# A recurrent layer on eight cores: keys unscaled with their turns cast to int32, low key weights on GpSimd, 16 warming products, and the feed-forward's first half ahead of the value sums in block 3

## The chip, the cores and the metric

The kernel runs on the 8 cores of one Trainium2 chip; each core computes one of the 8 sequences of the batch, with no traffic between cores. The time is device microseconds (us) of the slowest core. Engines are named as in the profile: PE is TensorE, DVE is VectorE, ACT is ScalarE, POOL is GpSimd, SP issues the loads and stores.

## The reference

Per sequence `x` has 512 positions of 128 features. With 16 heads of 64 channels (1024 channels in all):

```python
xn = layernorm(x)
k = exp(1j * 10 * (xn @ Wk));  v = xn @ Wv
rot = exp(1j * t * freqs)
pos   = real(cumsum(v * rot) * conj(rot)) / sqrt(t + 1)
assoc = real(cumsum(v * conj(shift(k, 1))) * k) / sqrt(t + 1)
s = (pos * gate[:, 0] + assoc * gate[:, 1]) @ Wo
# ternary weights: sign(w) where |w| > half the mean of |w|; rows divided by their rms before each
h = gelu(rmsnorm(xn) @ ternary(w_up).T)
g = silu(rmsnorm(h) @ ternary(w_down).T)
out = x + s * g
```

## The kernel before

The 1024 channels are worked in 8 blocks of 128 (`CB`), the loop variable is `c` in all engines; the text calls them block 0 to block 7. Every engine has a program of its own, written out by hand in the order in which it runs, and engines meet at semaphores (`wait_ge`, `then_inc`); no scheduler reorders anything. So an instruction that waits holds back everything behind it on its engine.

**Start.** PE begins with `warm_up(WARMERS)`, products of zeros that nobody reads. DVE computes the layernorm `xn`, PE transposes it, ACT rounds the transposed input to a high part `xnT[0]`, and DVE subtracts to get the low part `xnT[1]`. Weights are split in high and low parts in the same way: `k_high`/`v_high` on ACT, `k_low` on DVE, `v_low` on POOL, in pieces for block 0, blocks 1 to 3 and blocks 4 to 7 (`PIECES`).

**Keys.** `keys(c)` on PE is three products (high by high, high by low, low by high) into `ps_k`. The key weights are multiplied by `TURNS` (10 over two pi) when they are split, so `ps_k` holds turns. `whole(c)` on ACT adds 1.5 * 2^23 to it, which rounds to whole turns; `fraction(c)` on DVE takes them off; `key_trig(c)` on ACT makes cosine and sine. There is one `ps_k`, so `keys(c + 1)` waits for `fraction(c)`.

**Association path.** `values(c)` on PE fills `ps_v`; DVE does `bind_even`, `bind_odd`, `scan_assoc`, `sum_odd`; POOL does `probe_assoc`, `sum_probed`; PE does `project_assoc`. `values(c + 1)` waits for `bind_odd(c)`.

**Position path.** `value_sums(c)` on PE fills `ps_pd`; ACT scales half of it (`outer_scaled`); DVE does `chunk_weights`, `bind_pos`, `scan_pos`; POOL does `turn_back` and `y_sum`; PE does `project_parts`, which needs the weights `w_part` of `part_weights` on ACT. `POSITION_AT` says in which block which position step runs: steps 3 and 4 in block 3, 5 in block 4, 6 and 7 in block 5. There is one `ps_pd`, so the next `value_sums` waits for `chunk_weights`.

**Feed-forward.** `magnitudes` and `sign` on ACT, a product with `ones`, `threshold` and `ternary` on DVE make the ternary weights; `up(r)` on PE and `hidden(r)` on ACT (gelu, after a table load) for four groups of rows with two banks, so `up(2)` needs `hidden(0)` and `up(3)` needs `hidden(1)`; then `h_back`, `copy_h`, `squares` in blocks 4 and 5, and `down` in block 5.

**Tail.** After `bind_odd(6)` PE runs `values(7)`, the last projections, the lag products, and the sum of all parts into the output; DVE multiplies by the gate and adds `x`; SP stores.

## Time and profile before

| what | value |
|---|---|
| median of 3 runs | 82.98 us (82.42 to 83.07) |
| the profiled execution, its own time | 83.27 us |
| its span (first to last instruction, core 4, the slowest) | 81.5 us |
| spans of cores 0 to 7 | 80.7, 80.2, 81.3, 80.9, 81.5, 81.2, 79.5, 80.5 us |
| mean granted TensorE clock of cores 4 and 6 | 0.958 and 0.977 |
| busy share on core 4: PE, DVE, ACT, POOL | 81%, 78%, 68%, 73% |

1.77 us of the profiled execution lie outside the span. No engine is busy all the time and none is far behind the others, so the busy shares alone do not say what an edit is worth. The timelines do: they give each instruction's start and length, and in brackets the idle time before it with what ended it. All rows below are of core 4 unless their line says otherwise.

### The profile page before, as it was taken

How to read it: one execution, taken by the hardware profiler on the slowest of the kernel's cores; microseconds unless marked ns; L12 is line 12 of the kernel's file. 1: busy time of each engine (PE TensorE's matmuls, PEld its weight loads, DVE VectorE, ACT ScalarE, POOL GpSimd, SP SyncE). 2: the span in 40 equal slices, each digit the busy share in tenths (PEclk: the TensorE clock that was granted, in tenths of full speed). 3: DMA queues.
4: the chain of work that ended last, by engine and by line, in shares of the span. 5: the costliest groups of instructions: out<-in, count | busy, mean ns of one | idle time of the engine just before them, and what ended most of it. 6: DMA issues, size and time to landing. Idle time of an engine off the chain costs nothing.

```text
span 81.5 us, 1165 instructions; the slowest of 8 cores (79.5 to 81.5 us)
## 1 busy us (share of the span) xinstructions
PE 66.2 (81%) x321; PEld 47.5 (58%) x321; DVE 63.9 (78%) x142; ACT 55.1 (68%) x137; POOL 59.2 (73%) x66
## 2 busy tenths in 40 slices
PE   3999889489995990899472998979868999999920
PEld 1333467247661760748421884759727987999910
DVE  2299088899999989997998899895929799993160
ACT  4314279479994799993892449998899997690000
POOL 6748345996999789979926999899489789990000
PEclk9999999999999999957999579999999999999999
DMA  1368999400000000000000000000000000000003
GB/s 17 120 115 277 225 230 300 140 0 0 0 4 0 0 0 4 8 0 0 0 0 0 0 0 4 0 0 0 0 0 8 0 4 0 0 0 0 0 26 103
DMA packets 4166, 3.23 MB, mean 40 GB/s; under 512 B 320, under 2 KB 3392, under 8 KB 4160
## 3 DMA queue, kind: packets, MB, share of 16 engines
q1 hardware_dynamic: 4016, 3.15, 14.7%
q8 instruction: 2, 0.03, 0.2%
q14 instruction: 4, 0.03, 0.1%
q10 hardware_dynamic: 144, 0.02, 0.1%
HBM read 2.90 MB, written 0.26 MB: 39 GB/s over the span
## 4 chain that ended last, share of the span: by engine, by line
PE 41%; DVE 30%; ACT 16%; issue 8%; DVEq 1%; ACTq 0%
PE psum L673 10%; PE psum L682 10%; PE psum L703 8%; DVE assoc L368 4%; DVE turn_r L321 4%; DVE psum L361 4%; PE psum L709 3%; ACT w_part L563 3%; ACT h L579 3%; DVE assoc L353 3%; DVE assoc L372 3%; PE psum L768 2%; PE psum L762 2%; PE psum L727 2%; ACT outer L556 2%
## 5 line engine op out<-in xcount | busy, mean ns | idle before, releaser
L262 POOL TENSOR_TENSOR assoc<-assoc,trig 128x1024 f32<-128x1024 f32 x7 | 16.6, 2372 | 6.1 <-DVE assoc L372 6.1
L703 PEld LDWEIGHTS psum<-y,w_part 128*128 128x128 f32 x64 | 10.0, 227 | 3.5 <-issue 2.5
L250 POOL TENSOR_TENSOR turned<-pos_s,rot 128x512 f32<-128x512 f32 x8 | 10.7, 1336 | 0.9 <-DVE pos_s L347 0.8
L703 PE MATMUL psum<-y,w_part 128*128 128x128 f32 x64 | 10.0, 311 | 0.6 <-ACT w_part L563 0.6
L368 DVE TENSOR_TENSOR_SCAN assoc<-psum,assoc 128x255 f32<-128x255 f32 x16 | 10.1, 670 | 0.0
L563 ACT ACTIVATE w_part<-wo,coef 128x128 f32<-128x128 f32 x32 | 10.1, 395 | 0.0
L268 POOL TENSOR_TENSOR assoc<-assoc 128x512 f32<-128x512 f32 x7 | 9.4, 1336 | 0.5
L673 PE MATMUL psum<-warm_pe 128*128 128x512 bf16 x24 | 8.2, 521 | 1.2 <-DVE warm_pe L426 1.2
L331 DVE SCALAR_TENSOR_TENSOR psum<-psum,rot,outer 128x128 f32<-128x128 f32 x16 | 4.9, 354 | 3.2 <-ACT outer L556 2.2
L682 PE MATMUL psum<-xpd_hi,wv_hi 128*128 128x512 f32 x8 | 4.6, 575 | 3.5 <-DVE psum L331 3.1
L682 PE MATMUL psum<-xnT_hi,wv_hi 128*128 128x512 f32 x8 | 3.8, 479 | 4.3 <-DVE psum L361 4.2
L709 PE MATMUL psum<-assoc,wo 128*128 128x512 f32 x12 | 7.0, 670 | 0.0
L556 ACT ACTIVATE outer<-psum,rot 128x128 f32<-128x128 f32 x16 | 4.9, 363 | 2.6 <-PE psum L682 2.6
L321 DVE SCALAR_TENSOR_TENSOR turn_r<-turn_m,psum 128x512 f32<-128x512 f32 x8 | 5.4, 678 | 1.3 <-ACT turn_m L540 1.3
L673 PEld LDWEIGHTS psum<-warm_pe 128*128 128x128 bf16 x24 | 3.0, 128 | 5.9 <-issue 3.8
L361 DVE SCALAR_TENSOR_TENSOR psum<-psum,par,trig 128x512 f32<-128x512 f32 x8 | 6.0, 753 | 0.4
L353 DVE SCALAR_TENSOR_TENSOR assoc<-psum,par,trig 128x510 f32<-128x510 f32 x8 | 5.9, 740 | 0.5 <-ACT trig L550 0.5
L243 POOL TENSOR_TENSOR w_lag<-wo,coef 128x1536 f32<-128x1536 f32 x2 | 5.5, 2766 | 1.0 <-DVE coef L399 1.0
L540 ACT ACTIVATE turn_m<-psum 128x512 f32<-128x512 f32 x8 | 4.7, 583 | 2.1 <-PE psum L682 2.1
L372 DVE TENSOR_TENSOR assoc<-psum,assoc 128x512 f32<-128x512 f32 x8 | 5.5, 690 | 0.2
L716 PE MATMUL psum<-w_lag,wvt 128*128 128x384 f32 x16 | 5.5, 485 | 0.0
L547 ACT ACTIVATE trig<-turn_r 128x512 f32<-128x512 f32 x7 | 4.4, 624 | 1.4 <-DVE turn_r L321 1.4
(134 smaller groups left out, 172.0 us busy)
## 6 DMA issues: line engine op xcount, KB each, us to landing
wk_in<-w_k_dram SPq DMA_DIRECT2D x2, 256.0 KB, 6.0
wv_in<-w_v_dram SPq DMA_DIRECT2D x2, 256.0 KB, 5.5
wo<-w_o_dram SPq DMA_DIRECT2D x1, 512.0 KB, 7.1
wvt<-w_v_t_dram SPq DMA_DIRECT2D x1, 512.0 KB, 8.3
xt<-x_dram SPq DMA_DIRECT2D x1, 256.0 KB, 2.8
wu_in<-w_up_t_dram SPq DMA_DIRECT2D x1, 256.0 KB, 7.0
wd_in<-w_down_t_dram SPq DMA_DIRECT2D x1, 256.0 KB, 7.3
out_dram<-res SPq DMA_DIRECT2D x2, 128.0 KB, 2.3
```

The costliest lines, as they stand in the source:

```text
L250: nc.gpsimd.tensor_tensor(turned[:, :, :, :], pos_s[:, c % 2, :, :].unsqueeze(2).broadcast_to((P, 2, 2, NL)), chunk_rotors(c).unsqueeze(1) ...
L262: nc.gpsimd.tensor_tensor(rows, rows, trig[:, c % NT, :, :], ALU.mult).then_inc(s_aprobe, 1)
L268: nc.gpsimd.tensor_tensor(rows[:, COS, :], rows[:, COS, :], rows[:, SIN, :], ALU.add).then_inc(s_asummed, 1)
L321: nc.vector.scalar_tensor_tensor(turn_r[:, c % 2, :], turn_m[:, c % 2, :], ROUND, ps_k, ALU.subtract, ALU.subtract).then_inc(s_r, 1)
L353: nc.vector.scalar_tensor_tensor(assoc[:, c % NP, :, EVEN, 1:L], ps_v[:, 1:L].unsqueeze(1).broadcast_to((P, 2, L - 1)), gate_assoc[:, c:c ...
L361: nc.vector.scalar_tensor_tensor(ps_assoc, ps_v[:, L:T].unsqueeze(1).broadcast_to((P, 2, L)), gate_assoc[:, c:c + 1], trig[:, c % NT, :, 0 ...
L368: nc.vector.tensor_tensor_scan(row, ps_assoc[:, j, 0:L - 1], row, 0.0, ALU.add, ALU.add).then_inc(s_ascan, 1)
L563: nc.scalar.mul(w_part[:, c, n, :], wo[:, c, :], coef[:, c, n:n + 1]).then_inc(s_wpart, 1)
L673: nc.tensor.matmul(ps_k, warm_pe[:, 0:P], warm_pe[:, :], start=True, stop=True)
L682: last = nc.tensor.matmul(out, w[w_part][:, c * P:(c + 1) * P], data[x_part][:, :], start=(n == 0), stop=(n == 2))
L703: last = nc.tensor.matmul(ps_parts[:, n * NL:(n + 1) * NL], w_part[:, c, n, :], y[:, c % NY, n // 2, :], start=(c == 0 and n == 0), stop=( ...
L709: nc.tensor.matmul(ps_proj, wo[:, c, :], assoc[:, c % NP, COS, :, :].rearrange("p e l -> p (e l)"), start=(c == 0), stop=(c == CB - 3), sk ...
```

## The change

Four edits. (1) The key weights are split unscaled; `whole` multiplies by `TURNS` and casts to int32 in one ACT instruction, and `fraction` multiplies and subtracts the integer; the sign of the fraction turns, and with it the sine's scale. (2) The three `k_low` pieces go from DVE to POOL: piece 0 within `input_rms`, piece 1 behind it, piece 2 where `v_low(2)` was, and `v_low(2)` one block later. (3) `WARMERS` is 16 where it was 24. (4) In block 3 `up(0)` and `up(1)` run ahead of `project_parts` and `value_sums`, `up(2)` and `up(3)` between the sums; in every block `project_parts` runs ahead of the later `value_sums`; on ACT the gelus go ahead of `outer_scaled`, and `part_weights(3)` and `(4)` run at the start of block 2's extras; the product that sums the magnitudes moves ahead of `project_parts`.

```diff
-WARMERS = 24
+WARMERS = 16
...
+            def k_low(n):
+                pool.wait_ge(s_wkhi, n + 1)
+                nc.gpsimd.tensor_tensor(piece(wk[1], n), piece(wk_in, n), piece(wk[0], n).bitcast(F32), ALU.subtract).then_inc(s_wklo, 1)
...
                 if c == 0:
+                    k_low(2)
+                if c == 1:
                     v_low(2)
...
-                nc.vector.scalar_tensor_tensor(turn_r[:, c % 2, :], turn_m[:, c % 2, :], ROUND, ps_k,
-                                               ALU.subtract, ALU.subtract).then_inc(s_r, 1)
+                nc.vector.scalar_tensor_tensor(turn_r[:, c % 2, :], ps_k, TURNS, turn_n[:, c % 2, :],
+                                               ALU.mult, ALU.subtract).then_inc(s_r, 1)
...
-            def k_low(n):
-                dve.wait_ge(s_wkhi, n + 1)
-                nc.vector.scalar_tensor_tensor(piece(wk[1], n), piece(wk_in, n), TURNS, piece(wk[0], n).bitcast(F32),
-                                               ALU.mult, ALU.subtract).then_inc(s_wklo, 1)
...
-                nc.scalar.activation(piece(wk[0], n), piece(wk_in, n), ACT.Copy, scale=TURNS).then_inc(s_wkhi, 1)
+                nc.scalar.copy(piece(wk[0], n), piece(wk_in, n)).then_inc(s_wkhi, 1)
...
-                nc.scalar.activation(turn_m[:, c % 2, :], ps_k, ACT.Identity, bias=ROUND).then_inc(s_m, 1)
+                nc.scalar.mul(turn_n[:, c % 2, :], ps_k, TURNS).then_inc(s_n, 1)
...
                 if c == 2:
+                    part_weights(3)
+                    part_weights(4)
                     rotor_abs(2)
...
                     hidden(1)
+                    outer_scaled(POSITION_AT[3][1])
+                    hidden(2)
                     outer_scaled(POSITION_AT[4][0])
-                    hidden(2)
                     hidden(3)
...
-                for p in POSITION_AT[c][1:]:
-                    value_sums(p)
+                if c == 2:
+                    pe.wait_ge(s_wabs, 2)
+                    nc.tensor.matmul(ps_ff[1][:, 0:2], ones[:, :], wabs[:, :], start=True, stop=True).then_inc(s_wsum, 1)
+                if c == 3:
+                    up(0)
+                    up(1)
                 if c:
                     for p in POSITION_AT[c - 1]:
                         project_parts(p)
+                for p in POSITION_AT[c][1:]:
+                    value_sums(p)
+                if c == 3:
+                    up(2)
                 if c + 1 < CB and POSITION_AT[c + 1]:
                     value_sums(POSITION_AT[c + 1][0])
...
                 if c == 3:
-                    for r in range(R):
-                        up(r)
+                    up(3)
```

Below, the order of instructions at the three places that move. PE in block 3 before, from `project_assoc(2)`: `xpd` by `wv` are the value sums of steps 4 and 5, `y,w_part` is `project_parts(2)`, `wu` by `xnT` are the up products.

```order
L709 MATMUL psum<-assoc,wo 128x512
L682 MATMUL psum<-xpd_hi,wv_hi 128x512
L682 MATMUL psum<-xpd_lo,wv_hi 128x512
L682 MATMUL psum<-xpd_hi,wv_lo 128x512
L703 MATMUL psum<-y,w_part 128x128 x4
L682 MATMUL psum<-xpd_hi,wv_hi 128x512
L682 MATMUL psum<-xpd_lo,wv_hi 128x512
L682 MATMUL psum<-xpd_hi,wv_lo 128x512
L736 MATMUL psum<-wu,xnT_hi 128x512
L736 MATMUL psum<-wu,xnT_lo 128x512
L736 MATMUL psum<-wu,xnT_hi 128x512
L736 MATMUL psum<-wu,xnT_lo 128x512
```

PE in block 3 after the change, from the same product.

```order
L712 MATMUL psum<-assoc,wo 128x512
L739 MATMUL psum<-wu,xnT_hi 128x512
L739 MATMUL psum<-wu,xnT_lo 128x512
L739 MATMUL psum<-wu,xnT_hi 128x512
L739 MATMUL psum<-wu,xnT_lo 128x512
L706 MATMUL psum<-y,w_part 128x128 x4
L685 MATMUL psum<-xpd_hi,wv_hi 128x512
L685 MATMUL psum<-xpd_lo,wv_hi 128x512
L685 MATMUL psum<-xpd_hi,wv_lo 128x512
L739 MATMUL psum<-wu,xnT_hi 128x512
L739 MATMUL psum<-wu,xnT_lo 128x512
L685 MATMUL psum<-xpd_hi,wv_hi 128x512
```

Two up products stand ahead of `project_parts(2)`, that ahead of the sums of step 4, and the third up product behind these; before, all four came behind both sums. ACT in blocks 2 and 3 before, from the whole turns of block 5: `rot` are the last rotors, `psum<-wu_in` and `psum<-wd_in` the signs, `outer` step 3.

```order
L540 ACTIVATE turn_m<-psum 128x512
L521 ACTIVATE rot<-rot_r 128x384
L525 ACTIVATE rot<-rot_r 128x384
L527 ACTIVATE rot<-rot 128x384
L575 ACTIVATE psum<-wu_in 128x512
L575 ACTIVATE psum<-wd_in 128x512
L556 ACTIVATE outer<-psum,rot 128x128 x2
L563 ACTIVATE w_part<-wo,coef 128x128 x4
L547 ACTIVATE trig<-turn_r 128x512
L548 ACTIVATE trig<-turn_r 128x512
L550 ACTIVATE trig<-trig 128x512
L540 ACTIVATE turn_m<-psum 128x512
```

ACT after the change, from the same instruction.

```order
L539 ACTIVATE turn_n<-psum 128x512
L562 ACTIVATE w_part<-wo,coef 128x128 x8
L520 ACTIVATE rot<-rot_r 128x384
L524 ACTIVATE rot<-rot_r 128x384
L526 ACTIVATE rot<-rot 128x384
L574 ACTIVATE psum<-wu_in 128x512
L574 ACTIVATE psum<-wd_in 128x512
L555 ACTIVATE outer<-psum,rot 128x128 x2
L546 ACTIVATE trig<-turn_r 128x512
L547 ACTIVATE trig<-turn_r 128x512
L549 ACTIVATE trig<-trig 128x512
L539 ACTIVATE turn_n<-psum 128x512
```

The part weights of blocks 3 and 4 now stand ahead of the rotors and the signs, and those behind `outer` are gone. POOL in blocks 0 and 1 before: from the first `probe_assoc` to the second.

```order
L262 TENSOR_TENSOR assoc<-assoc,trig 128x1024
L268 TENSOR_TENSOR assoc<-assoc 128x512
L250 TENSOR_TENSOR turned<-pos_s,rot 128x512
L256 TENSOR_TENSOR y<-turned 128x128
L257 TENSOR_TENSOR y<-turned 128x128
L239 TENSOR_TENSOR wv_lo<-wv_in,wv_hi 128x512
L262 TENSOR_TENSOR assoc<-assoc,trig 128x1024
```

POOL after the change, over the same stretch.

```order
L265 TENSOR_TENSOR assoc<-assoc,trig 128x1024
L271 TENSOR_TENSOR assoc<-assoc 128x512
L253 TENSOR_TENSOR turned<-pos_s,rot 128x512
L259 TENSOR_TENSOR y<-turned 128x128
L260 TENSOR_TENSOR y<-turned 128x128
L238 TENSOR_TENSOR wk_lo<-wk_in,wk_hi 128x512
L265 TENSOR_TENSOR assoc<-assoc,trig 128x1024
```

The low key weights of blocks 4 to 7 stand where the low value weights of these blocks were; `v_low(2)` now follows step 1.

## Rows read from the trace of the kernel before

**Rows 1.** The page, chain that ended last, shares of the span by engine.

```profile
PE 41%; DVE 30%; ACT 16%; issue 8%; DVEq 1%; ACTq 0%
```

**Rows 2.** Timeline of core 4, PE, start of the kernel: start us, us, what, [idle before].

```profile
1.24 8.18 PE L673 MATMUL psum<-warm_pe 128*128 128x512 bf16 x24 [1.24 <-DVE warm_pe L426]
9.25 0.60 PE L785 MATMUL psum<-signed,xn 128*128 128x128 f32 x4
10.39 0.50 PE L682 MATMUL psum<-xnT_hi,wk_hi 128*128 128x512 f32 x1 [0.54 <-ACT xnT_hi L607]
```

**Rows 3.** Timeline of core 4, weight loads (PEld), last warming products.

```profile
6.76 0.15 PEld L673 LDWEIGHTS psum<-warm_pe 128*128 128x128 bf16 x1 [0.28 <-issue]
7.09 1.83 PEld L673 LDWEIGHTS psum<-warm_pe 128*128 128x128 bf16 x9 [0.18 <-issue]
```

**Rows 4.** Timeline of core 6, weight loads (PEld), warming products.

```profile
4.20 3.34 PEld L673 LDWEIGHTS psum<-warm_pe 128*128 128x128 bf16 x16 [0.28 <-issue]
```

**Rows 5.** Timeline of core 4, DVE, the normalised input.

```profile
6.24 1.11 DVE L447 TENSOR_SCALAR xn<-xt,mean_var,small 128x128 f32<-128x128 f32 x4
```

**Rows 6.** Timeline of core 4, DVE, blocks 0 and 1.

```profile
23.08 1.62 DVE L376 SCALAR_TENSOR_TENSOR wk_lo<-wk_in,wk_hi 128x512 fp32r<-128x512 f32 x1
...
25.55 0.74 DVE L361 SCALAR_TENSOR_TENSOR psum<-psum,par,trig 128x512 f32<-128x512 f32 x1
```

**Rows 7.** Timeline of core 4, POOL, blocks 0 and 1.

```profile
22.87 1.28 POOL L268 TENSOR_TENSOR assoc<-assoc 128x512 f32<-128x512 f32 x1
24.10 1.73 POOL L250 TENSOR_TENSOR turned<-pos_s,rot 128x512 f32<-128x512 f32 x1
...
26.73 1.30 POOL L239 TENSOR_TENSOR wv_lo<-wv_in,wv_hi 128x512 fp32r<-128x512 f32 x1
```

**Rows 8.** Timeline of core 4, ACT, blocks 1 and 2.

```profile
28.49 0.57 ACT L540 ACTIVATE turn_m<-psum 128x512 f32<-128x512 f32 x1
...
36.75 0.60 ACT L575 ACTIVATE psum<-wu_in 128x512 f32<-128x512 f32 x1
```

**Rows 9.** Groups by line: the part weights: busy us, mean ns.

```profile
L563 ACT ACTIVATE w_part<-wo,coef 128x128 f32<-128x128 f32 x32 | 10.1, 395 | 0.0
```

**Rows 10.** Timeline of core 4, DVE, blocks 3 and 4.

```profile
38.94 0.76 DVE L361 SCALAR_TENSOR_TENSOR psum<-psum,par,trig 128x512 f32<-128x512 f32 x1
...
40.20 0.74 DVE L391 SCALAR_TENSOR_TENSOR wu<-h,wthr,psum 128x512 fp32r<-128x512 f32 x1
...
48.83 0.76 DVE L361 SCALAR_TENSOR_TENSOR psum<-psum,par,trig 128x512 f32<-128x512 f32 x1
```

**Rows 11.** Timeline of core 4, ACT, block 3.

```profile
45.95 0.62 ACT L556 ACTIVATE outer<-psum,rot 128x128 f32<-128x128 f32 x2 [2.65 <-PE psum L682]
```

**Rows 12.** Timeline of core 4, PE, block 4.

```profile
50.96 0.39 PE L682 MATMUL psum<-xnT_hi,wv_hi 128*128 128x512 f32 x1
...
56.51 1.04 PE L745 MATMUL psum<-signed,h 128*128 128x128 f32 x8
```

**Rows 13.** Timeline of core 4, ACT, block 5.

```profile
61.74 0.63 ACT L547 ACTIVATE trig<-turn_r 128x512 f32<-128x512 f32 x1
```

**Rows 14.** Timeline of core 4, PE, block 5 and the tail.

```profile
61.46 0.50 PE L682 MATMUL psum<-xpd_hi,wv_hi 128*128 128x512 f32 x1 [0.97 <-DVE psum L331]
...
63.15 3.74 PE L752 MATMUL psum<-wd,hT 128*128 128x128 f32 x32
67.00 0.50 PE L682 MATMUL psum<-xnT_hi,wv_hi 128*128 128x512 f32 x1
```

**Rows 15.** Timeline of core 4, DVE, block 5 and the start of 6.

```profile
64.01 0.62 DVE L331 SCALAR_TENSOR_TENSOR psum<-psum,rot,outer 128x128 f32<-128x128 f32 x2 [0.53 <-ACT outer L556]
...
66.18 0.76 DVE L361 SCALAR_TENSOR_TENSOR psum<-psum,par,trig 128x512 f32<-128x512 f32 x1
```

**Rows 16.** Timeline of core 4, PE, the same two products at either clock.

```profile
27.85 1.02 PE L709 MATMUL psum<-assoc,wo 128*128 128x512 f32 x2
...
34.38 1.91 PE L709 MATMUL psum<-assoc,wo 128*128 128x512 f32 x2
```

More of the change, by code:

```diff
@@ L547, in key_trig @@
                     nc.scalar.activation(trig[:, n, COS, :], turn_r[:, c % 2, :], ACT.Abs).then_inc(s_abs, 1)
[L548 removed]
+                nc.scalar.activation(trig[:, n, SIN, :], turn_r[:, c % 2, :], ACT.Sin, scale=SIN_SCALE).then_inc(s_sin, 1)
                 act.wait_ge(s_abs, c + 1)
@@ L627, in _ @@
                 for p in POSITION_AT[c][1:]:
-                    outer_scaled(p)
+                    if c != 3:
+                        outer_scaled(p)
                 if c == 1:
@@ L815, in _ @@
                     lag_products(1).then_inc(s_lag, 1)
-                if c == 2:
-                    pe.wait_ge(s_wabs, 2)
-                    nc.tensor.matmul(ps_ff[1][:, 0:2], ones[:, :], wabs[:, :], start=True, stop=True).then_inc(s_wsum, 1)
                 if c == 3:
-                    for r in range(R):
-                        up(r)
+                    up(3)
                 if c == 4:
```

15 lines of the change are left out of this document (6 added, 9 removed).

## The prediction

> **What bounds the kernel now.** I read first the page's chain that ended last: PE 41%, DVE 30%, ACT 16% of the span [rows 1]. No engine owns the end, so a saved microsecond counts only where its engine is the late one, and I walk the timelines of core 4, the slowest, stage by stage. At the start PE is late: it works through 24 warming products and takes up the transposes at 9.25 us, and the first key product starts at 10.39 [rows 2], though DVE had the normalised input ready at 6.24 + 1.11 = 7.35 [rows 5]. In blocks 0 to 2 it is DVE, which has hardly an idle moment between its instructions. In block 3 it is a ring: ACT stands idle for 2.65 us until PE has the sums of step 4 [rows 11], because these wait for DVE, and only afterwards come gelu and all that ACT does in blocks 4 and 5. There ACT is late and DVE waits for it, 0.53 us at step 7 for one [rows 15]. The tail is PE alone, from `values(7)` at 67.00 [rows 14] on, and it is not touched by the change. So the question is how much earlier `values(7)` starts.
>
> **Fewer warming products.** Nine of them have their loads within 1.83 us from 7.09 [rows 3], that is 8 spacings of 0.21 us. Eight products less bring the transposes to 9.25 - 8 x 0.21 = 7.55 us, still behind the input at 7.35, so nothing else is late at once and `keys(0)` starts at 8.7: **1.7 us** on core 4. On core 6 the closely spaced products begin at 4.20 already [rows 4], its warming would end before its input is there, and it gains less; but it isn't the core that is timed. The spread between cores should shrink.
>
> **Low key weights 0 and 1 on POOL.** They leave DVE at a place where DVE then waits for the turns of block 0, so DVE gains nothing. On POOL piece 0 fills the gap ahead of the last power and piece 1 comes before `v_low(0)`. With pieces of about 0.45 and 1.0 us both are ready when their product is due. The risk is a collision with `rotor_abs` and `key_abs` on DVE, of which more below: between 0 and 0.45 us, and I take 0.25 from the start's gain, which leaves **1.45 us**.
>
> **Low key weights 2 (block 0).** On DVE this instruction took 1.62 us, and `bind_odd(1)` came at 25.55 [rows 6]. It reads two tiles of SBUF and began at 23.08 while a POOL instruction ran until 22.87 + 1.28 = 24.15; its end, 24.70, is 0.55 after that, and the POOL instruction behind it took 1.73 [rows 7] against 1.27 to 1.29 for its kind later on (an estimate: 0.45 of it was the wait). I read this as one holding up the other. Without it DVE has `rotor_r(1)` next, which overlapped it by 0.08, so its start moves by 1.54. So `bind_odd(1)` comes at 25.55 - 1.45 - 1.54 = **22.6**. The Trainium skill (SBUF — State Buffer, on the shared port pair) says that a DVE instruction with two SBUF inputs and a GpSimd instruction exclude each other for a whole instruction; the trace agrees. By that rule the saving is 1.54 us, by the row's shape alone (0.7 us for a DVE instruction of 512 columns) it would be 0.6.
>
> **What this move costs.** On POOL the piece stands where `v_low(2)` stood at 26.73 with 1.30 us [rows 7]. It starts at 26.73 - 1.45 - 0.45 = 24.8 and ends at **26.1**. Its product, the third of `keys(4)`, would otherwise be due at about 24.7. PE thus stands for 1.4 us with `keys(4)` open, and behind it wait `project_assoc(0)`, `project_parts(0)`, `value_sums(2)`, and on ACT `whole(4)`: it ran at 28.49 [rows 8], would run at 25.4, and now runs at 26.1 + 0.45 = 26.55. DVE isn't touched by that in block 1: its extra there, `lag_low`, needs ACT only at 28.5 and gets it at 28.75, which costs 0.2. `v_low(2)` one block later delays POOL's second probe by 0.7 us, which its later idle time takes up.
>
> **Turns as int32.** Same count of instructions on the same engines. ACT wrote 128x384 rotor turns to int32 in about the time of any other of its instructions, and DVE's subtraction of them was no slower than one of f32 of this width. Bounds -0.1 to +0.1 us for each of the 8; I take nothing.
>
> **Block 2 on ACT.** From `whole(4)` ACT runs without a break now. Before, from there to the first sign it was 36.75 - 28.49 = 8.26 us [rows 8]. Eight part weights come in between, 8 x 10.1 / 32 = 2.5 us by the busy time of the group, 2.35 by spacing [rows 9]; I take 2.35. The first sign starts at 26.55 + 8.26 + 2.35 = 37.15 and ends at 37.7. DVE is ready earlier: threshold and `bind_odd(3)` lose the 0.6 us that DVE waited for PE at the slower clock, `bind_odd(3)` comes at about 35.4 and `ternary(0)` could start at 35.4 + (40.20 - 38.94) = 36.7 [rows 10]. It has to wait until **37.7**: 1.0 us of new wait, and 40.20 - 37.7 = 2.5 us earlier than before.
>
> **Block 3.** From `ternary(0)` to `bind_odd(4)` it was 48.83 - 40.20 = 8.63 us [rows 10], with a wait of 0.26 for `outer_scaled(4)`. PE has `up(0)` and `up(1)` at 39.1 to 40.1, ACT loads the gelu table while it would have waited, does `hidden(0)` and `hidden(1)` by 43.2 and `outer_scaled(4)` right behind, at the moment at which DVE wants it. What is queued behind the two `up` on PE is `project_parts(2)` and the sums of step 4, which wait for DVE anyhow until 41.7. `bind_odd(4)` comes at 37.7 + 8.63 - 0.26 = **46.05**.
>
> **Blocks 4 and 5.** PE did from `values(5)` to `h_back` 56.51 - 50.96 = 5.55 us, with 0.58 of waiting for part weights in it [rows 12] that are there early now: 4.97. `values(5)` starts 0.77 after `bind_odd(4)`, at 46.8, `h_back` at 51.8. From there ACT needs for the copies, one square, `outer_scaled(6)` and four part weights as long as before, 61.74 - 56.51 = 5.23 us [rows 12, 13]: 57.0. Now `project_parts(5)`, which needs these weights, stands ahead of the sums of step 7. The two together are 63.15 - 61.46 = 1.69 us, the `down` products behind them 67.00 - 63.15 = 3.85 [rows 14]. So PE is free for `values(7)` at 57.0 + 1.69 + 3.85 = **62.55**. The other condition, `bind_odd(6)`: step 7 on DVE can begin 0.7 after the sums, at 59.4, and takes 66.18 - 64.01 = 2.17 to `bind_odd(6)` [rows 15], 0.8 to its end: 62.4. POOL, which has lost most of its idle time, reaches `y_sum(7)` at 63.6 and PE wants it at 64.1. The three nearly tie, and PE ends last: 67.00 - 62.55 = **4.45 us** earlier.
>
> **The sum.** Span 81.5 - 4.45 = 77.05, profiled time 83.27 - 4.45 = 78.8. The profiled execution was 0.29 above the median of its three runs, so I forecast **78.5 us** against 82.98. Within 1% (82.15 to 83.8) counts as no change; that is about what a measurement of this kernel tells apart.
>
> **Rivals.** (a) *The later engines don't tie.* If `keys(4)` finds its low weights in time (POOL ahead by a microsecond) ACT isn't late at the signs and DVE alone sets the pace: the new waits of 0.2, 1.0 and about 0.4 at step 7 go, 1.6 less: 76.9 us. Against it: POOL runs without a break up to that piece. 12%. (b) *PE stays at the lower clock after the shorter warming.* On core 4 the products were spaced by 0.43 us until 7.09 and by 0.21 after, on core 6 the change came at 4.20 [rows 3, 4]: 14 slow ones here, 8 there. With 16 in all, a core on which it comes later still enters `keys(0)` to `keys(1)` at half rate; these some 14 products of 0.21 to 0.23 us before the second fraction would take twice that, of which about half lies behind ACT and DVE: 1.5 us, 80.0 us. The Trainium skill (TensorE: Matmul & The Clock Gate, Part 1) reports 6, 11 or 14 slow products for one kernel from run to run; the trace shows 8 to 14 between cores. 10%. (c) *PE drops to the lower clock where it now waits,* at 24.7 to 26.1 or between the sums of step 3 and `values(4)`. The two association products took 1.91 us for 1.02 [rows 16] in such a stretch. If it falls on `project_parts(2)` and the sums of step 4, or on blocks 4's products, which are on the path, it costs 0.3 to 2 us: up to 80.5. Against it: PE's long waits of before get shorter. 17%. (d) *Slower than before: the lower clock stays.* PE has 21.6 us of work at the full clock between 36.2 and 62.5, and 4.7 us idle. Half the clock throughout costs 21.6 - 4.7 = 17 us, 95 us. It turns the sum from 10 us of such work on (4.7 absorbed, 4.45 gained, 0.8 for the 1%). The longest stretch at the lower clock in this trace is under 4 us. 2%. (e) *The edits do what they say but a queue I hold for free isn't* (the up products wait for the signs with `value_sums(4)` behind them, beyond what is counted): 82.5, 3%.
>
> **How the numbers follow.** Forecast 56%, with 77.6 to 79.6 for it from the collision at the start (0.45), int32 (0.8 over 8) and PE's spacing. The 80% range goes from rival (a) to the worse end of (c): 76.9 to 80.6. Faster by over 1%: 56 + 12 + 10 + 17 = 95%; within 1%: 3%; slower: 2%.
>
> **What would show it.** In the new profile: transposes at 7.5 on core 4 and spans of the cores closer together; no low key weights on DVE and `bind_odd(1)` near 22.6; a break of over 1 us within `keys(4)`, ended by POOL; `ternary(0)` waiting about 1 us for a sign; gelu at 42 instead of 49; `project_parts(5)` waiting for part weights; `values(7)` near 62.5. The prediction is wrong if the break in `keys(4)` isn't there, if DVE waits in block 3 longer than 1 us, or if PE runs at the lower clock in more than one stretch.

## The result and the profile after

The changed kernel takes **80.68 us** (median of 4 runs, 80.61 to 80.84) against 82.92 (82.42 to 83.07): the ratio is 0.974, 95% interval 0.970 to 0.979, so it is 2.6% faster. The prediction said 78.5 us with 76.9 to 80.6 as its range. The sign was right, and on the core that it walked the steps came nearly as forecast; the gain was 2.2 us where 4.5 was forecast, and the time lies just outside the range. Besides the runs counted here there are slower ones in which one half of the chip has cores at a lower granted clock; they are left out of all figures below, and since the falls of the clock described there can put a run among them (two of four each for e7 and e14, at 79.8 to 81.3 us), the figures for the slowest core flatter such kernels.

The profiled execution took 80.62 us with a span of 78.9, 1.72 us outside it. Its cores took 77.8, 78.9, 77.9, 78.1, 77.6, 77.7, 78.1 and 77.6 us (cores 0 to 7). The slowest is now core 1; core 4, on which the prediction was worked out, has 77.6. The page's chain that ended last, for core 1, answers to [rows 1]: PE still has the largest share but 27% where it was 41%, and DMA (7 of its 11% are the landing of the first value weights) and POOL are in it.

```profile
PE 27%; DVE 21%; ACT 20%; DMA 11%; POOL 9%; issue 7%; SPq 0%; DVEq 0%; ACTq 0%
```

I first follow **core 4** through the steps. The timeline of its PE at the start answers to [rows 2]: the warming ends by itself, and PE now waits for the input for 0.23 us. The first key product starts at 8.38, 2.0 us earlier than before.

```profile
1.24 5.41 PE L676 MATMUL psum<-warm_pe 128*128 128x512 bf16 x16 [1.24 <-DVE warm_pe L428]
6.88 1.01 PE L788 MATMUL psum<-signed,xn 128*128 128x128 f32 x4 [0.23 <-DVE xn L449]
8.38 0.49 PE L685 MATMUL psum<-xnT_hi,wk_hi 128*128 128x512 f32 x1 [0.50 <-ACT xnT_hi L606]
```

DVE of core 4, its first absolute value of key turns and `bind_odd(1)`, which answers to the second line of [rows 6]. The first took 1.06 us where the kernel before had 0.71; `bind_odd(1)` comes at 22.53, forecast 22.6.

```profile
11.18 1.06 DVE L426 SCALAR_TENSOR_TENSOR trig<-turn_r 128x512 f32<-128x512 f32 x1
...
22.53 0.75 DVE L368 SCALAR_TENSOR_TENSOR psum<-psum,par,trig 128x512 f32<-128x512 f32 x1
```

The low key weights 2 on POOL, and the third product of `keys(4)` on PE, which waits 1.02 us for them (forecast: end at 26.1, wait 1.4).

```profile
24.82 1.27 POOL L238 TENSOR_TENSOR wk_lo<-wk_in,wk_hi 128x512 fp32r<-128x512 f32 x1
```

```profile
26.14 0.50 PE L685 MATMUL psum<-xnT_hi,wk_lo 128*128 128x512 f32 x1 [1.02 <-POOL wk_lo L238]
```

ACT of core 4, `whole(4)` (with the wait that the break on PE gives it) and the first sign, which answer to [rows 8]; the forecast had them at 26.55 and 37.15. Then the gelus, at 42.3 where `hidden(0)` was at 49.07 before.

```profile
26.68 0.60 ACT L539 ACTIVATE turn_n<-psum 128x512 int32<-128x512 f32 x1 [1.10 <-PE psum L685]
...
37.29 0.59 ACT L574 ACTIVATE psum<-wu_in 128x512 f32<-128x512 f32 x1
...
42.30 1.27 ACT L578 ACTIVATE h<-psum,small 128x512 f32<-128x512 f32 x2
```

DVE of core 4: `ternary(0)` waits 0.99 us for that sign, as forecast, and `bind_odd(4)` starts at 46.50, forecast 46.05 and 48.83 before [rows 10].

```profile
37.99 0.75 DVE L393 SCALAR_TENSOR_TENSOR wu<-h,wthr,psum 128x512 fp32r<-128x512 f32 x1 [0.99 <-ACT psum L574]
...
46.50 0.76 DVE L368 SCALAR_TENSOR_TENSOR psum<-psum,par,trig 128x512 f32<-128x512 f32 x1
```

PE of core 4, blocks 4 and 5, which answers to [rows 12, 14]: `h_back`, `project_parts(5)` with 1.50 us of waiting for part weights, the `down` products, and `values(7)` at 63.18, forecast 62.55, before 67.00.

```profile
52.14 1.04 PE L748 MATMUL psum<-signed,h 128*128 128x128 f32 x8
...
57.62 1.13 PE L706 MATMUL psum<-y,w_part 128*128 128x128 f32 x8 [1.50 <-ACT w_part L562]
...
59.28 3.74 PE L755 MATMUL psum<-wd,hT 128*128 128x128 f32 x32
63.18 0.50 PE L685 MATMUL psum<-xnT_hi,wv_hi 128*128 128x512 f32 x1 [0.17 <-DVE psum L368]
```

So on core 4 the walk was right to 0.63 us at its last step. What it didn't see stands on **core 1**. ACT of core 1 gets its first key weights at 8.27 (core 4: 7.35) and its first value weights at 9.90 (8.61), so `bind_odd(0)` starts at 16.35 there and at 15.62 on core 4.

```profile
8.27 0.30 ACT L530 CAST wk_hi<-wk_in 128x128 fp32r<-128x128 f32 x1 [1.44 <-DMA wk_in<-w_k_dram]
...
9.90 0.62 ACT L534 CAST wv_hi<-wv_in 128x512 fp32r<-128x512 f32 x1 [0.38 <-DMA wv_in<-w_v_dram]
```

In block 3 both cores have PE waiting 1.21 us for DVE ahead of the sums of step 5. Afterwards the products on core 1 follow each other at 0.43 to 0.52 us, on core 4 at 0.23 to 0.34. PE of core 1:

```profile
45.75 0.73 PE L685 MATMUL psum<-xpd_hi,wv_hi 128*128 128x512 f32 x1 [1.21 <-DVE psum L338]
46.27 0.63 PE L685 MATMUL psum<-xpd_lo,wv_hi 128*128 128x512 f32 x1
46.70 0.63 PE L685 MATMUL psum<-xpd_hi,wv_lo 128*128 128x512 f32 x1
```

The windows say why: core 1, us of the stretch, busy us (and count) of PE, PEld, DVE, ACT, POOL, then the granted clock as a share of the higher level. It is at the lower one (1.2 GHz) from about 46 us to after 49. On core 4 it stays at 1.00.

```profile
44.00:46.00 2.00, 0.79 (x3) 0.36 (x3) 1.83 (x7) 1.42 (x4) 1.92 (x3) 0.96 0.00 0
46.00:48.00 2.00, 2.00 (x5) 1.17 (x4) 1.83 (x6) 0.63 (x2) 1.92 (x3) 0.50 0.00 0
48.00:50.00 2.00, 2.00 (x7) 1.63 (x7) 1.97 (x5) 1.76 (x2) 1.45 (x3) 0.68 0.01 4
```

From `bind_odd(4)` to `h_back` core 1 takes 6.18 us (47.25 to 53.43) and core 4 takes 5.64 (46.50 to 52.14). The late start (0.73) and the lower clock (0.54) make up the 1.3 us between the two spans, and the start is the larger part. A fall of the clock alone needn't cost anything: cores 0 and 2 were at the lower level from 38 to 41 us, and from `bind_odd(0)` to `h_back` they took 36.54 and 36.57 us, where core 4 with no fall took 36.52. Core 0, windows as above:

```profile
38.00:40.00 2.00, 2.00 (x5) 0.90 (x3) 1.78 (x3) 2.00 (x6) 1.23 (x3) 0.50 0.00 0
40.00:42.00 2.00, 2.00 (x9) 1.61 (x8) 1.76 (x5) 1.98 (x4) 0.40 (x1) 0.65 0.00 0
```

### The profile page after: what moved, and what is told of

Its sections match the earlier page's. It is cut to its first block, busy times and chain, and to the rows that moved or that the text cites. A ratio compares the mean times of both kernels' runs of the same rounds, so it can differ in the third digit from the quotient of the medians.

```text
span 78.9 us, 1149 instructions; the slowest of 8 cores (77.6 to 78.9 us)
## 1 busy us (share of the span) xinstructions
PE 62.4 (79%) x313; PEld 44.6 (56%) x313; DVE 62.2 (79%) x139; ACT 55.2 (70%) x137; POOL 60.7 (77%) x69
## 4 chain that ended last, share of the span: by engine, by line
PE 27%; DVE 21%; ACT 20%; DMA 11%; POOL 9%; issue 7%; SPq 0%; DVEq 0%; ACTq 0%
PE psum L685 8%; DMA wv_in<-w_v_dram 7%; PE psum L706 6%; ACT w_part L562 6%; DMA xt<-x_dram 4%; POOL assoc L265 3%; DVE assoc L375 3%; PE psum L771 2%; DVE turn_r L328 2%; PE psum L765 2%; PE psum L730 2%; PE psum L712 2%; ACT turn_n L539 2%; DVE psum L368 2%; ACT outer L555 2%
## 5 line engine op out<-in xcount | busy, mean ns | idle before, releaser
L706 PEld LDWEIGHTS psum<-y,w_part 128*128 128x128 f32 x64 | 7.9, 192 | 3.8 <-issue 3.3
L706 PE MATMUL psum<-y,w_part 128*128 128x128 f32 x64 | 8.3, 277 | 1.5 <-ACT w_part L562 1.5
L685 PE MATMUL psum<-xnT_hi,wv_hi 128*128 128x512 f32 x8 | 4.4, 555 | 3.2 <-DVE psum L368 3.2
L539 ACT ACTIVATE turn_n<-psum 128x512 int32<-128x512 f32 x8 | 4.7, 590 | 2.8 <-PE psum L685 2.8
L676 PE MATMUL psum<-warm_pe 128*128 128x512 bf16 x16 | 5.4, 513 | 1.2 <-DVE warm_pe L428 1.2
L328 DVE SCALAR_TENSOR_TENSOR turn_r<-psum,turn_n 128x512 f32<-128x512 f32 x8 | 5.4, 681 | 1.1 <-ACT turn_n L539 1.1
L712 PE MATMUL psum<-assoc,wo 128*128 128x512 f32 x12 | 6.1, 592 | 0.0
L685 PE MATMUL psum<-xnT_hi,wk_hi 128*128 128x512 f32 x8 | 3.4, 431 | 2.9 <-DVE turn_r L328 1.5
L549 ACT ACTIVATE trig<-trig 128x512 f32<-128x512 f32 x8 | 5.0, 628 | 0.6 <-DVE trig L426 0.6
```

The lines of the kernel that those rows point to most:

```text
L328: nc.vector.scalar_tensor_tensor(turn_r[:, c % 2, :], ps_k, TURNS, turn_n[:, c % 2, :], ALU.mult, ALU.subtract).then_inc(s_r, 1)
L539: nc.scalar.mul(turn_n[:, c % 2, :], ps_k, TURNS).then_inc(s_n, 1)
L685: last = nc.tensor.matmul(out, w[w_part][:, c * P:(c + 1) * P], data[x_part][:, :], start=(n == 0), stop=(n == 2))
L706: last = nc.tensor.matmul(ps_parts[:, n * NL:(n + 1) * NL], w_part[:, c, n, :], y[:, c % NY, n // 2, :], start=(c == 0 and n == 0), stop=( ...
L712: nc.tensor.matmul(ps_proj, wo[:, c, :], assoc[:, c % NP, COS, :, :].rearrange("p e l -> p (e l)"), start=(c == 0), stop=(c == CB - 3), sk ...
```

## The experiments

Every kernel was timed in turns with the kernel before on the same chip. The chips differ: e1 to e4 and e9 to e12 ran on one, e5 to e8 and e13 and e14 on one each, and the changed kernel was timed in the first comparison alone, so every difference from it goes across groups. Of each run there is the span of all eight cores, so the table also has the span of the median core and of the slowest, each as a median over the runs. Some kernels have only one or two runs that count.

| kernel | time, us (runs) | median core | slowest core |
|---|---|---|---|
| before (with e1 to e4; e5 to e8; e9 to e12; e13, e14) | 83.00; 83.22; 83.03; 83.10 | 80.0; 80.45; 80.25; 80.1 | 81.3; 81.5; 81.3; 81.4 |
| changed | 80.68 (4) | 77.9 | 78.95 |
| e1 before, 16 warming products | 81.45 (2) | 79.2 | 79.7 |
| e2 changed, 24 warming products | 81.03 (4) | 79.0 | 79.3 |
| e3 changed, low key weights on DVE | 80.78 (2) | 78.25 | 79.05 |
| e4 changed, old order | 81.22 (1) | 78.3 | 79.5 |
| e5 changed, low key weights 2 ahead of the first probe | 80.46 (4) | 77.3 | 78.7 |
| e6 changed, low value weights 1 behind the absolute value | 81.56 (2) | 77.65 | 79.85 |
| e7 changed, sums of step 7 first | 79.41 (2) | 77.4 | 77.7 |
| e8 changed, weights loaded without waiting for x | 81.22 (3) | 78.05 | 79.5 |
| e9 changed, two waits of PE filled | 80.07 (4) | 77.65 | 78.35 |
| e10 e7 and e9 | 79.05 (3) | 77.05 | 77.3 |
| e11 changed, signs first | 80.17 (2) | 77.4 | 78.45 |
| e12 e5, e7 and e9 | 79.14 (3) | 77.2 | 77.4 |
| e13 e12 and a third wait filled | 79.12 (3) | 75.9 | 77.3 |
| e14 e13 and e6 | **77.53** (2) | 75.45 | 75.8 |

Taken by the ratio to the kernel before of its own group, the changed kernel is at 0.974, e5 at 0.967, e6 at 0.981 and e8 at 0.974. So by the ratio e5 gains 0.6 us over the changed kernel and not 0.2, e6 loses 0.5 and not 0.9, and e8 loses nothing.

### The parts of the change (e1 to e4)

**e1**, the kernel before with 16 warming products:

```diff
-WARMERS = 24
+WARMERS = 16
```

> The kernel before with 16 warming products in place of 24, nothing else. Theory 1 (the prediction sized the start on the one core whose clock rose last; on the other cores PE is held by the input or by the weights' landing): bind_odd(0) comes about 1.0 us earlier on the median core and the time falls by 0.9 to 1.3 us, to about 81.8. Rival (the start gives its full 1.7 us and the loss lies in later blocks): the time falls by 1.6 or more, to 81.3 or less.

81.45 us, 1.55 less than before; `bind_odd(0)` starts at 15.07 to 15.73 on the eight cores where it was 15.71 to 17.09. Between the two theories, and in time nearer to the rival: alone the edit gives almost what the prediction had for the start. But that is the slowest core's gain (1.6 us); the span of the median core falls by 0.8 alone, so there the start is worth about half of what core 4 showed.

**e2**, the changed kernel with 24 again:

```diff
-WARMERS = 16
+WARMERS = 24
```

> The changed kernel with 24 warming products again. Theory 1: 0.9 to 1.3 us slower than the changed kernel, about 81.7. Rival (the full 1.7 us): 82.4. Second rival (once the low key weights are on GpSimd the start is bound by landings and collisions, so warming costs nothing): within 0.4 us of the changed kernel, 80.7 to 81.1.

81.03 us, within 0.4 of the changed kernel, as the second rival said. But not for its reason: the start did get later, and the median core's span with it, by 1.15 us. The slowest core's rose by 0.35 alone. So in the changed kernel some 0.8 us of what the start gave is lost on the slowest core, and this is the first sign that the loss isn't on the path that all cores share. It is also a warning: in the profiled execution the four cores whose clock never fell (0, 5, 6, 7) begin their transposes last, at 8.67 to 9.20 us, and end at 78.9 to 79.3; the four with a fall begin at 7.73 to 8.30 and end at 77.8 to 79.0.

**e3**, the low key weights on DVE again, where they were:

```diff
 (GpSimd)
-                k_low(0)
...
-            k_low(1)
...
-                    k_low(2)
-                if c == 1:
                     v_low(2)
 (VectorE)
+            k_low(0)
             rotor_abs()
+            k_low(1)
...
                 if c == 0:
+                    k_low(2)
                     rotor_r(1)
```

> The changed kernel with the three low key weights back on VectorE where they stood, and the last low value weights back in block 0. Theory: the piece in block 0 costs VectorE 1.5 us again, but the break in the keys of block 4, the 1.0 us wait for the sign and the 0.35 to 0.45 us collision at the first absolute value go, so the two nearly cancel: 80.5 to 81.1. Rival (moving the piece is worth its whole 1.54 us): about 82.2.

80.78 us (80.53 and 81.03, two runs): the two nearly cancel. In time this edit of the change brings 0.1 us, which two runs 0.5 apart can't tell from nothing, and on the median core 0.4. On core 4 the timelines show the trade: `bind_odd(1)` comes at 23.49, 0.96 later than in the changed kernel, and `bind_odd(4)` at 46.24, 0.26 earlier. What the edit saves on DVE in block 0 comes back as the collision at the start, the break in `keys(4)` and the wait for the sign.

**e4**, PE's and ACT's loops of before in the changed kernel:

```diff
-                    part_weights(3)
-                    part_weights(4)
                     rotor_abs(2)
...
-                if c + 1 in (1, 2, 5, 6, 7):
+                if c + 1 < CB:
                     part_weights(c + 1)
...
-                if c == 3:
-                    up(0)
-                    up(1)
+                for p in POSITION_AT[c][1:]:
+                    value_sums(p)
                 if c:
                     for p in POSITION_AT[c - 1]:
                         project_parts(p)
-                for p in POSITION_AT[c][1:]:
-                    value_sums(p)
-                if c == 3:
-                    up(2)
...
                 if c == 3:
-                    up(3)
+                    for r in range(R):
+                        up(r)
```

> The changed kernel with TensorE's and ScalarE's order in blocks 2 to 5 as before (all up products behind the sums, part weights one block ahead). Theory: ScalarE stands idle in block 3 again and blocks 4 and 5 become late by what the order had given, 1.3 to 2 us: about 82.3. Rival (what the order gives in block 3 is lost again to the 1.0 us wait for the signs, to part weights ahead of the sums of step 7 and to the lower clock): within 0.6 us of the changed kernel, 80.7 to 81.3.

81.22 us in one run, 0.5 more than the changed kernel and 0.4 on the median core: the rival, as far as one run tells. Its ACT timeline, core 4, shows the trade. The sign is at 34.78 where it is at 37.29 with the new order, and `bind_odd(4)` then starts at 45.24 instead of 46.50. Then ACT stands for 2.14 us at `outer_scaled(4)` and for 1.35 at the gelu, `h_back` comes at 52.64 instead of 52.14, but `values(7)` at 63.12 instead of 63.18. So on core 4 the whole of the reorder's gain is gone by the end of block 5, into the wait that its early part weights made and to the new place of the part products (e11 and e7 below take these two apart).

```profile
34.78 0.60 ACT L574 ACTIVATE psum<-wu_in 128x512 f32<-128x512 f32 x1
...
41.92 0.63 ACT L555 ACTIVATE outer<-psum,rot 128x128 f32<-128x128 f32 x2 [2.14 <-PE psum L681]
...
45.20 1.27 ACT L578 ACTIVATE h<-psum,small 128x512 f32<-128x512 f32 x2 [1.35 <-PE psum L735]
```

### The new waits, one by one (e5 to e8)

**e5**:

```diff
+            k_low(2)
             for c in range(CB - 1):
                 probe_assoc(c)
...
                 if c == 0:
-                    k_low(2)
```

> The changed kernel with the low key weights of blocks 4 to 7 ahead of GpSimd's first probe in place of behind step 0. Theory (the break in the keys of block 4 makes ScalarE late, it the signs, and they the ternary weights): the break of 1.05 us goes, the first sign comes 1.0 us earlier, the wait of 1.0 us before the ternary weights shrinks to under 0.2 us and the median core's span falls by 0.7 to 1.0 us, the time to about 79.9. Rival (GpSimd, now 1.2 us later in all its later steps, becomes the bound): no gain, 80.5 to 81.2.

The break goes and so does the wait for the sign. DVE of core 4: `ternary(0)` at 36.94, 0.14 behind its predecessor's end, 1.05 us earlier than in the changed kernel.

```profile
36.12 0.68 DVE L327 SCALAR_TENSOR_TENSOR turn_r<-psum,turn_n 128x512 f32<-128x512 f32 x1
36.94 0.75 DVE L392 SCALAR_TENSOR_TENSOR wu<-h,wthr,psum 128x512 fp32r<-128x512 f32 x1
```

The median core's span falls by 0.6 us and that of some cores to 76.2. But the slowest is still at 78.7 (clock 0.927 to 0.975 on these cores), and the time falls by 0.2 only (0.6 by the ratio). The mechanism of the theory holds, its time holds at most in part, and the rival's reason, a later GpSimd, isn't what the cores at 76.2 show.

**e6**:

```diff
+            pool.wait_ge(s_abs, 1)
             v_low(1)
```

> The changed kernel with GpSimd waiting for VectorE's first absolute value of the key turns before it subtracts the low value weights of blocks 1 to 3. Theory (the two instructions collide, 1.06 to 1.17 us on VectorE where it was 0.71): the absolute value takes 0.7 us again and everything behind comes 0.35 to 0.45 us earlier: 80.3. Rival (the collision isn't what lengthens it, or the next wait takes its place): 80.7.

The absolute value takes 0.69 us on all cores, as the theory says, and the median core gains 0.2. The program is 0.9 us *slower* (0.5 by the ratio). In the two runs the slowest core is core 1, at 80.3 (clock 0.952) and 79.4 (0.978), and in the profiled execution it is core 1 too, at 79.8. There its weights land late (8.53 us), it starts `bind_odd(4)` at 47.09 and needs 7.20 us to `h_back`, for 5.64 to 5.66 on cores 0, 2, 3 and 5; it has the lower clock at 38 to 41 and 48 to 51 us.

**e7**:

```diff
+                if c == 5:
+                    value_sums(7)
                 if c:
                     for p in POSITION_AT[c - 1]:
                         project_parts(p)
-                for p in POSITION_AT[c][1:]:
-                    value_sums(p)
+                if c == 3:
+                    value_sums(4)
```

> The changed kernel with the sums of step 7 ahead of project_parts(5) again, in block 5 alone. Theory (the sums stand behind a wait of 1.5 us for part weights): step 7 on VectorE begins 1 us earlier and values(7) starts 0.7 to 0.9 us earlier: 79.9. Rival (the down products come no earlier, since ScalarE's weights and the parts still stand ahead of them): within 0.3 us, 80.4 to 80.9.

79.41 us: 1.3 us less in time, 0.5 on the median core, the rest on the slowest. PE of core 3: the sums of step 7 wait for DVE, the parts follow without a wait, `values(7)` starts at 62.61. From `h_back` (52.11) that is 10.50 us, for 11.04 in the changed kernel (52.14 to 63.18 on core 4, the same on core 3), so the edit itself brings 0.54. It doesn't keep the clock up: cores 0 and 4 have the lower one between 44 and 49 us here too.

```profile
57.06 0.50 PE L685 MATMUL psum<-xpd_hi,wv_hi 128*128 128x512 f32 x1 [0.97 <-DVE psum L338]
...
57.86 1.05 PE L706 MATMUL psum<-y,w_part 128*128 128x128 f32 x8
...
62.61 0.50 PE L685 MATMUL psum<-xnT_hi,wv_hi 128*128 128x512 f32 x1
```

**e8**:

```diff
-            sp.wait_ge(s_x, 16)
             sp.dma_start(half_of(wk_in, 0), half_of(w_k, 0)).then_inc(s_wk[0], 16)
```

> The changed kernel with the loads of the key and value weights issued at once behind that of the input, without the wait for its landing. Theory 1 (on the slowest core the first weights land late, 8.3 and 9.9 us for 6.6 and 8.4 on the others, and this keeps the slowest core 1.1 us above the median one): the weights land before 7 us on all cores and the excess of the slowest core over the median one shrinks by 0.3 to 0.5 us, the time to about 80.2. Rival (the input shares the transfer engines with them and lands later): the start comes 0.5 us or more later on all cores, 81.3 or more.

The weights arrive in time for ACT to start on them at 6.6 to 7.5 us on all cores instead of 6.5 to 8.3. That takes the late landing away, though not down to what was expected: the input takes 3.5 us to land for 2.9 and the median core is 0.2 us later. The slowest core isn't helped, 79.5 (0.85, 1.55 and 0.4 above the median core), and in the two later runs it has the clock at 0.951. So the late landing isn't what usually makes the slowest core, though in the changed kernel's profiled execution it was the larger part.

### The lower clock (e9 to e14)

**e9** lets PE work while it waits, on products of zeros into banks that are free then:

```diff
-                act.wait_ge((s_laglo, s_wthr)[n], 1)
+                act.wait_ge((s_fill, s_wthr)[n], 1)
...
+                if c == 3:
+                    pe.wait_ge(s_laglo, 1)
+                    warm_up(8, ps_ff[0]).then_inc(s_fill, 1)
                 if c + 1 < CB:
                     values(c + 1)
...
                     up(2)
+                    pe.wait_ge(s_gelu, 2)
+                    warm_up(5, ps_ff[1])
```

> The changed kernel with products of zeros in TensorE's two long waits: eight ahead of values(4), five between up(2) and the sums of step 5; their results are read by nobody. Theory 1 (the slowest core is one whose clock fell to half in one of these waits and then ran block 3 or 4 at half rate, 1.1 to 1.4 us behind the median core): no core runs below 0.97 of the clock, the median core stays at about 77.8, the slowest comes to 78.2 or less and the time to about 79.9. Rival 1 (the slowest core is slow because of the landing of its first weights): the slowest stays at 78.9, the time at 80.7. Rival 2 (the products of zeros themselves hold up what waits behind them): the median core is 0.5 us or more later.

80.07 us, 0.6 less, and the slowest core at 78.35. In the profiled execution the eight cores lie between 77.4 and 77.8, none of them at the lower clock between 26 and 62 us. Cores 2 and 3 have a fall at 16 to 20 us, and end latest, by 0.1. Core 1, the same stretches as above, and one of the two fillings, which PE has done before the product behind it may start:

```profile
44.00:46.00 2.00, 1.88 (x9) 1.03 (x8) 1.83 (x7) 0.81 (x2) 2.00 (x2) 1.00 0.00 0
46.00:48.00 2.00, 1.11 (x5) 0.62 (x4) 1.87 (x5) 1.84 (x4) 1.42 (x4) 1.00 0.00 0
```

```profile
34.50 1.90 PE L677 MATMUL psum<-warm_pe 128*128 128x512 bf16 x8
36.60 0.50 PE L687 MATMUL psum<-xnT_hi,wv_hi 128*128 128x512 f32 x1 [0.20 <-DVE psum L369]
```

The first sign now waits for the filling, whose bank it writes; apart from that nothing of the kernel's own work was changed, and the median core moved by 0.2 alone. So this edit shows what the clock in these two waits costs: 0.6 us of time, by the ratio too. It doesn't bring the 78.2 of the first theory. The slowest core stays 0.65 us above the median one, in runs whose lowest clock is 0.974 or more, and in one of them all eight cores are at 1.000 and core 7 ends 0.95 above the median. That part isn't the clock, and its cause stays open.

**e10** is e9 with e7's edit:

```diff
+                if c == 5:
+                    value_sums(7)
                 if c:
                     for p in POSITION_AT[c - 1]:
                         project_parts(p)
```

> The same with the sums of step 7 ahead of project_parts(5), which by itself brought the median core to 77.4. Theory 1: 79.3 to 79.5 in every run, and no run with a core at 79 or more. Rivals as for the kernel with filled gaps alone: 80.3, or a median core at 77.9.

79.05 us, slowest core 77.3, 0.25 above the median one: the first theory, a little below its range. e7 without any filling has an excess of 0.3, so the small one here is no proof for the filling; e10 is 0.35 us ahead of e7 in time and level with it by the ratio to the kernel before (0.955 for both).

**e11** puts the signs ahead of the part weights:

```diff
                 if c == 2:
-                    part_weights(3)
-                    part_weights(4)
                     rotor_abs(2)
                     rotor_trig(2)
                     sign(0)
                     sign(1)
+                    part_weights(3)
...
                     nc.scalar.activation(warm[:, :], warm[:, :], ACT.Silu)
+                    part_weights(4)
```

> The changed kernel with the part weights of block 3 behind the signs and sums of step 3 in block 2, and those of block 4 behind the last gelu. Theory (the eight part weights ahead of the signs make VectorE wait 1.0 us for the ternary weights and bring nothing): the first sign comes 2.3 us earlier, the ternary weights 1.0 us earlier, bind_odd(4) 0.8 to 1.0 us earlier and the time falls by 0.5 to 1.0 us, to about 80.0. Rival (ScalarE, which does the same work in all, is late in block 4 instead, as with the old order): 80.6 to 81.2.

80.17 us. The first sign comes at 34.6 to 35.5 (2.4 earlier) and `bind_odd(4)` 1.1 earlier on most cores. The part weights' place was wrong. The two runs are at 79.78 and 80.56, so the rival, 80.6 or more, isn't met, but by little for one of them; the timelines speak more plainly against it, with `values(7)` at 61.79 to 62.74 on cores 1, 2, 4, 6 and 7, where the changed kernel has 62.99 to 64.48 on all eight. Again cores with a fall of the clock between 44 and 50 us (0, 3 and 5) end at 77.9 to 78.1, and of those without any fall three (2, 6, 7) at 76.3 to 76.7 and core 4, whose weights land late, at 77.1.

**e12** is e10 with e5's edit:

```diff
+            k_low(2)
             for c in range(CB - 1):
                 probe_assoc(c)
...
                 if c == 0:
-                    k_low(2)
```

> Changed kernel with the sums of step 7 first, the low key weights 2 ahead of GpSimd's first probe, and the two waits filled. Theory 1: the median core at 76.3 to 76.8 and the slowest within 0.5 us of it, the time about 78.8. Rival (GpSimd, 1.2 us later, becomes the bound behind block 3): no better than without that move, 79.4.

79.14 us, as if the third edit did nothing. The cores tell it: core 3 ends at 75.5, core 4 at 77.6. With `keys(4)` unbroken PE waits for 2.05 us ahead of `values(3)` on both, and on core 4 (and 1, 2 and 5) the clock falls then: from `bind_odd(3)` to `bind_odd(4)` core 3 takes 10.00 us and core 4 takes 11.51. Core 4, windows as above, then the two association products on core 3 and on core 4:

```profile
28.00:30.00 2.00, 0.03 (x1) 0.03 (x1) 1.97 (x6) 2.00 (x8) 1.92 (x3) 1.00 0.00 0
30.00:32.00 2.00, 2.00 (x7) 1.63 (x8) 1.97 (x4) 2.00 (x6) 1.92 (x4) 0.77 0.00 0
32.00:34.00 2.00, 2.00 (x6) 0.97 (x5) 1.80 (x5) 2.00 (x7) 2.00 (x2) 0.50 0.03 8
```

```profile
30.97 1.02 PE L713 MATMUL psum<-assoc,wo 128*128 128x512 f32 x2
```

```profile
31.80 1.91 PE L713 MATMUL psum<-assoc,wo 128*128 128x512 f32 x2
```

**e13** fills that wait as well:

```diff
             for c in range(CB):
+                if c == 2:
+                    warm_up(8, ps_ff[1])
```

> The kernel of all three edits with TensorE's wait ahead of values(3) filled too, by eight products of zeros. Theory 1 (moving the low key weights brings its microsecond, and the lower clock in blocks 2 and 3, entered in that wait on four of eight cores, takes it back on the slowest core): no core falls to half the clock in these blocks, the slowest comes to 76.2 or less and the time to 77.9. Rival (the later GpSimd or another wait takes it on these cores): still 79.1.

The clock stays up in blocks 2 and 3 as the theory says, the median core is at 75.9, and the time is still 79.12, as the rival says. The fall that e9 had on two cores at the start is there on six: on cores 1 to 5 and 7 the clock is at half between 16 and 20 us, behind the wait for `fraction(1)` at the start, and there the lag products are late for `keys(4)`, which starts at 26.17 on core 1 and at 24.45 on core 0. PE of core 1, that wait, and products behind it at half rate:

```profile
14.52 0.50 PE L686 MATMUL psum<-xnT_hi,wk_hi 128*128 128x512 f32 x1 [1.40 <-DVE turn_r L328]
...
16.81 0.63 PE L686 MATMUL psum<-xnT_hi,wv_hi 128*128 128x512 f32 x1
...
19.37 2.99 PE L720 MATMUL psum<-w_lag,wvt 128*128 128x384 f32 x8
```

**e14** adds e6's edit:

```diff
+            pool.wait_ge(s_abs, 1)
             v_low(1)
```

> The same with GpSimd waiting for VectorE's first absolute value of the key turns ahead of the low value weights of blocks 1 to 3. Theory (the collision costs 0.35 to 0.45 us on the path at the start, hidden in the earlier attempt by the clock): 0.3 to 0.4 us faster than without it, 77.5. Rival (what is gained at the start is lost at the next wait): the same time, 77.9.

The wait for `fraction(1)` falls from 1.40 to 1.03 us. The time is 77.53 us (77.52 and 77.55), against 83.1 for the kernel before in the same turns: 0.933. All sixteen spans of the two runs lie between 75.2 and 75.8. DVE and PE of core 4: the absolute value, and the start of `keys(2)` with its wait:

```profile
10.98 0.69 DVE L427 SCALAR_TENSOR_TENSOR trig<-turn_r 128x512 f32<-128x512 f32 x1
```

```profile
13.86 0.50 PE L687 MATMUL psum<-xnT_hi,wk_hi 128*128 128x512 f32 x1 [1.03 <-DVE turn_r L329]
```

The gain over e13 is 1.6 us where the collision accounts for 0.4. The rest goes with the clock, which stayed up on all cores until 74 us in the profiled execution: the six cores of e13 whose clock fell at 16 us end at 77.1 to 77.5, the two others at 75.8. This is the best version found; it rests on two runs.

## Why the prediction was wrong, by its steps

**Right, or nearly.** On core 4 each step came within 0.65 us: `bind_odd(1)` 22.53 (22.6), `whole(4)` 26.68 (26.55), the first sign 37.29 (37.15), `ternary(0)` 37.99 (37.7) with the new wait of 1.0 us that was forecast, `bind_odd(4)` 46.50 (46.05), `h_back` 52.14 (51.8), `project_parts(5)` waiting for part weights, `values(7)` 63.18 (62.55). The int32 turns cost nothing: 590 ns for one of ScalarE's where it was 583, 681 for VectorE's where it was 678. Without low key weights 2 `rotor_r(1)` follows at once, and from `bind_odd(0)` to `bind_odd(1)` it is 6.91 us where it was 8.46, that is 1.55 less for 1.54 forecast. The reading of their 1.62 us as a mutual block held too. In e3 they are on DVE again: on core 1 they take 1.60 us and end 0.54 after POOL's instruction, and POOL's next one takes 1.72; on core 0, where POOL's instruction ends sooner behind their start, they take 0.93 and end again 0.54 after it, and POOL's next one takes 1.60 for 1.27. Core 1 and core 0 of e3, DVE and then POOL:

```profile
21.40 1.60 DVE L375 TENSOR_TENSOR wk_lo<-wk_in,wk_hi 128x512 fp32r<-128x512 f32 x1
...
21.19 1.27 POOL L267 TENSOR_TENSOR assoc<-assoc 128x512 f32<-128x512 f32 x1
22.42 1.72 POOL L249 TENSOR_TENSOR turned<-pos_s,rot 128x512 f32<-128x512 f32 x1
```

```profile
21.33 0.93 DVE L375 TENSOR_TENSOR wk_lo<-wk_in,wk_hi 128x512 fp32r<-128x512 f32 x1
...
19.34 2.38 POOL L261 TENSOR_TENSOR assoc<-assoc,trig 128x1024 f32<-128x1024 f32 x1
21.79 1.60 POOL L267 TENSOR_TENSOR assoc<-assoc 128x512 f32<-128x512 f32 x1
```

**Wrong: "The sum".** That step took the 4.45 us by which core 4 gets faster off the time of the program. Core 4 was the slowest before because its clock rose last at the start and fell twice. The sum removed both handicaps and gave the changed kernel none. Of core 6 the prediction says that "it isn't the core that is timed", and it doesn't ask which core will be timed afterwards. Of the 2.2 us that are missing, 1.9 are in the spans (78.95 for 77.05): 0.55 is the walk's own error on core 4, up to `values(7)`, and 1.35 is what the slowest core of eight has over core 4 (0.3 of it what the median core has). The last 0.3 us are the step down from the profiled run to the median, which the changed kernel's runs don't have. On the median core the change is worth 2.1 to 2.6 us by the groups of the table, not 4.45.

**What makes the slowest core.** In part the clock, in part other things. Rival (c) had the mechanism, with 0.3 to 2 us on the path, but only as something that might happen, and behind other waits: the fall that cost core 1 its 0.54 us came behind the wait ahead of the sums of step 5. In three of the four runs of the changed kernel the slowest core is one at 0.927 to 0.951 (in e6's profile 0.950 means two stretches at the lower clock). The 18 spans with 0.974 to 0.978, that is with one fall or so, have a median of 77.8 us, the ten above that 77.65, so one fall is seldom what makes a core the last. e9 takes the clock away in two waits and with it 0.6 us of time and 0.4 of the 1.1 us that the slowest core has over the median one; the other 0.65 have no cause that a run shows. In the profiled execution the late start of core 1 was 0.73 of 1.3 us. e2 and e7 have an excess of 0.3 without any filling.

Rival (b) was no loss in these profiles: with 16 products the transposes start at 6.65 to 7.67 us. Rival (a), whose price was 1.6 us, can be read in part from e5: with the low weights in time the wait for the sign goes and `bind_odd(4)` comes 1.05 us earlier on core 4, and the median core gains 0.6.

**Mis-sized.** The collision at the start was taken at 0.25 and was 0.35 to 0.45. From `ternary(0)` to `bind_odd(4)` 8.37 was forecast and 8.51 measured, from there to `h_back` 5.75 forecast and 5.64 measured, from there to `values(7)` 10.75 forecast and 11.04 measured. The reorder was counted as a gain throughout; e4 gives it 0.4 us on the median core, in one run, because its own part weights, ahead of the signs, cost 1.1 in block 3 (e11), and the moved part products cost 0.5 in block 5 (e7).

## What to carry to other kernels

A program on eight cores ends with its slowest core, so an edit must be costed on the median core, and what sets the slowest one above it must be costed for the kernel *after* as well; the handicap of the core that happened to be slowest isn't gained. When an edit shortens the work between two waits of TensorE, look at the granted clock behind these waits, on every core. Filling two of them with products of zeros that nobody reads brought 0.6 us by itself (e9), and edits that "did nothing" in time (e12, e13) had brought 1.1 to 1.5 us on the cores whose clock stayed up, and the time showed it only once no core's clock fell (e14). Before an instruction is moved ahead of others to fill an idle place, look at who waits for those that it now delays.
